# A new slot table for the software pipeline of an audio tower: projections, layer norm, shared networks and prefix sums in other slots

**Profiler page.** The page is one execution under the profiler, slowest core; times in us unless marked ns, Lnnn a source line. Parts: engine busy times, 40 slices in busy tenths (PEclk is TensorE's granted clock), DMA queues, the critical chain, the costliest instruction groups (busy, mean ns, idle before and its releaser), DMA issues. The chain is left out here.

```text
span 3258.1 us, 53064 instructions
## 1 busy us (share of the span) xinstructions
PE 2898.4 (89%) x14620; PEld 2323.4 (71%) x14620; DVE 1979.9 (61%) x7307; ACT 1609.2 (49%) x3130; POOL 904.1 (28%) x786
## 2 busy tenths in 40 slices
PE   7999688989999989999988999998989956999995
PEld 5888577777777777777777777777777744666563
DVE  3321677777777777777777777777777741222221
ACT  2210455555555555555555555555555523555553
POOL 0000111111211111122111112211111223888887
PEclk9999899999999999999999999999999977999998
DMA  5321400000000000000000000000000017888885
GB/s 170 123 102 67 140 19 21 15 15 15 20 17 16 24 15 15 15 18 20 15 21 19 15 15 16 20 17 17 22 15 15 15 33 200 187 191 184 177 188 98
DMA packets 140249, 189.70 MB, mean 58 GB/s; under 512 B 42896, under 2 KB 106896, under 8 KB 140048
## 3 DMA queue, kind: packets, MB, share of 16 engines
q1 hardware_dynamic: 73568, 152.45, 15.2%
q0 software_dynamic: 64896, 35.24, 8.0%
q10 hardware_dynamic: 1584, 0.15, 0.0%
HBM read 127.14 MB, written 62.51 MB: 58 GB/s over the span
## 5 line engine op out<-in xcount | busy, mean ns | idle before, releaser
L854 ACT ACTIVATE a<-bank,ntau 111x221 f32<-111x221 f32 (+1 forms) x1024 | 399.3, 442 | 626.8 <-DVE ntau L1018 619.0
L801 PE MATMUL bank<-at_full,v_full 111*128 111x222 f32 (+1 forms) x2048 | 518.1, 376 | 71.5 <-ACT at_full L875 71.0
L1002 DVE MAX8 cand<-bank 111x8 f32<-111x221 f32 (+1 forms) x1024 | 352.7, 386 | 368.2 <-PE bank L755 349.3
L755 PE MATMUL bank<-k_full,q_only 128*111 128x222 f32 (+1 forms) x2048 | 500.9, 369 | 2.7 <-ACT a L854 2.7
L801 PEld LDWEIGHTS bank<-at_full,v_full 111*128 111x128 f32 (+1 forms) x2048 | 368.8, 196 | 178.9 <-ACT at_full L875 161.9
L1495 POOL DMA_INDIRECT out_T<-yrow,ids x280 | 432.0, 1543 | 150.9 <-issue 83.9
L755 PEld LDWEIGHTS bank<-k_full,q_only 128*111 128x111 f32 (+1 forms) x2048 | 375.9, 184 | 41.6 <-issue 11.8
L1005 DVE MATCH_REPLACE8 z_rest<-cand,bank 111x221 f32<-111x221 f32 (+1 forms) x1024 | 379.8, 379 | 0.0
L1100 POOL DMA_INDIRECT bins<-xrow,slot_i x256 | 352.8, 1378 | 87.8 <-issue 74.8
L1009 DVE MAX8 cand<-z_rest 111x8 f32<-111x221 f32 (+1 forms) x1024 | 348.7, 382 | 37.5
L875 ACT ACTIVATE at_full<-bank 111x442 f32<-111x442 f32 x512 | 274.9, 537 | 195.5 <-PE bank L787 194.2
(11 more groups left out here) (199 smaller groups left out, 5082.3 us busy)
## 6 DMA issues: line engine op xcount, KB each, us to landing
wb<-wblk SPq DMA_DIRECT2D x70, 768.0 KB
raw<-in_xT SPq DMA_DIRECT2D x32, 792.0 KB, 5.9
xr<-bins SPq DMA_DIRECT2D x70, 288.0 KB, 2.9
h_scratch<-stage SPq DMA_DIRECT2D x8, 888.0 KB, 4.9
h_next<-h_scratch SPq DMA_DIRECT2D x32, 222.0 KB, 6.0
h_res<-h_scratch SPq DMA_DIRECT2D x32, 222.0 KB, 2.5
out_T<-brow SPq DMA_DIRECT2D x32, 222.0 KB
bins<-zrows SPq DMA_DIRECT2D x18, 288.0 KB, 2.1
```

Source lines behind the costliest of these rows:

```text
L755: last = nc.tensor.matmul(z[u % 2][0:NI[c], c * TP:(c + 1) * TP], q_only[j][p][:, q0:q0 + NI[c]], k_full[p][:, b * TP:(b + 1) * TP], start ...
L801: last = nc.tensor.matmul(y[:, b * TP:(b + 1) * TP], v_full[0:n, b, jc, cols], at_full[u % 2][0:n, jc, :], start=u == 0 and jc == 0, stop= ...
L854: last = nc.scalar.activation(a[u % 2][0:NI[c], c, 0:T], z[u % 2][0:NI[c], c * TP:c * TP + T], ACT.Relu, bias=ntau[0:NI[c], u, c:c + 1])
L1002: nc.vector.max(cd[0:NI[c], c, 0:8], zu[0:NI[c], c * TP:c * TP + T])
```

**Old kernel.**

| | before |
|---|---|
| median of 3 runs | 3258.58 us (3257.87 to 3258.88) |
| profiled execution | 3259.8 us, span 3258.1 us |
| TensorE matmul busy | 2898.4 us, 89% |
| VectorE busy | 1979.9 us, 61% |
| ScalarE busy | 1609.2 us, 49% |
| GpSimd busy | 904.1 us, 28% |
| 1000 to 1800 us: TensorE, VectorE, ScalarE busy | 727.61, 605.23, 439.36 of 800 us |
| 1000 to 1800 us: granted TensorE clock | 0.96 |

**Reference program.**

```python
def reference(x, ...):
    h = tok(x, W0, b0, pos0, W1, b1, pos1, W2, b2, pos2, scale_emb)   # 127 + 63 + 31 = 221 tokens
    h = h + attn(layernorm(h), W_qkv, W_out, b_out)
    h = h + ffn(layernorm(h), gate_w, gate_b, sw1, sb1, sw2, sb2, rw1, rb1, rw2, rb2)
    return h

def sparsemax(z):
    z_sorted = flip(sort(z)); cssv = cumsum(z_sorted)
    k = sum(1 + arange(1, n + 1) * z_sorted > cssv)
    tau = (cssv[k - 1] - 1) / k
    return maximum(z - tau, 0)

def attn(x):                      # 8 heads
    q, k, v = split(x @ W_qkv)
    return concat(sparsemax(q @ k.T * 64 ** -0.5) @ v) @ W_out + b_out

def ffn(t):                       # 2 shared networks, 8 experts, 2 chosen for each token
    shared = sum_n(gelu(t @ sw1[n].T + sb1[n]) @ sw2[n].T) + sb2.sum(0)
    top_v, top_i = top_k(softmax(t @ gate_w.T + gate_b), 2)
    routed = sum_e(cw[:, e] * (gelu(t @ rw1[e].T + rb1[e]) @ rw2[e].T + rb2[e]))
    return shared + routed
```

**Modification.** The table SHARED, the slots of the shared networks (UP_AT, and with it the down products three slots later), of the exponential, softmax, top 2, ids, combination and scatter are others, and `g_raw` has four buffers in place of two. All products and instructions stay the same in number and shape. The projections of later head pairs (part "h"), once spread over slots 2 to 18, are in slots 0 to 8. The second layer norm has its mean in slot 3 as before, its variance in slot 7 (was 5) and its spread in slot 9 (was 7); gate logits go from 9 to 11, the transposed rows from 11 to 13, and the first layer norm's mean from 13 to 12, variance 17 to 16, spread 19 to 18. The up products begin in slot 11 (was 9) and end in 25 (was 26); the prefix sums move from 15 to 20. The combination `acc` moves on VectorE from slot 31 to 29. The eight scatters go from the odd slots 17 to 31 to slots 22 to 29.

```diff
-SHARED = {2: [("q", 1, "h")], 3: [("mean2", 0, "f")], 4: [("k", 1, "h")], 5: [("var2", 0, "f")],
-          6: [("v", (0, 0, 1), "h")], 7: [("spread2", 0, "f")], 8: [("v", (0, 1, 1), "h")], 9: [("logits", 0, "f")],
-          10: [("q", 2, "h")], 11: [("xrow", 0, "f")], 12: [("k", 2, "h")], 13: [("mean", 0, "n")],
-          15: [("prefix", 0, "f"), ("v", (1, 0, 1), "h")], 16: [("q", 3, "h")], 17: [("var", 0, "n"), ("v", (1, 1, 1), "h")],
-          18: [("k", 3, "h")], 19: [("spread", 0, "n")],
-          22: [("v", (0, 0, 0), "n")], 24: [("v", (0, 1, 0), "n")], 26: [("q", 0, "n")],
-          28: [("k", 0, "n")], 29: [("v", (1, 0, 0), "n")], 31: [("v", (1, 1, 0), "n")], 33: [("base", 0, "f")]}
-UP_AT = {9: 0, 11: 1, 14: 2, 16: 3, 19: 4, 21: 5, 24: 6, 26: 7}
-EXP_AT, SOFTMAX_AT, TOP2_AT, IDS_AT = 10, 11, 13, 12
-COMBINE_AT = 31
+SHARED = {0: [("v", (0, 0, 1), "h")], 1: [("v", (0, 1, 1), "h")],
+          2: [("q", 1, "h"), ("v", (1, 0, 1), "h")], 3: [("mean2", 0, "f"), ("k", 1, "h")],
+          4: [("v", (1, 1, 1), "h")], 5: [("q", 2, "h")],
+          6: [("k", 2, "h"), ("q", 3, "h")], 7: [("var2", 0, "f")],
+          8: [("k", 3, "h")], 9: [("spread2", 0, "f")],
+          11: [("logits", 0, "f")], 12: [("mean", 0, "n")], 13: [("xrow", 0, "f")],
+          16: [("var", 0, "n")], 18: [("spread", 0, "n")], 20: [("prefix", 0, "f")],
+          22: [("v", (0, 0, 0), "n")], 26: [("q", 0, "n")], 27: [("v", (0, 1, 0), "n")],
+          29: [("k", 0, "n")], 30: [("v", (1, 0, 0), "n")], 31: [("v", (1, 1, 0), "n")],
+          33: [("base", 0, "f")]}
+UP_AT = {11: 0, 12: 1, 14: 2, 16: 3, 18: 4, 22: 5, 24: 6, 25: 7}
+EXP_AT, SOFTMAX_AT, TOP2_AT, IDS_AT = 12, 13, 15, 14
+COMBINE_AT = 29
 
 def scatter_at(s):
-    return (s - 17) // 2 if s % 2 and 17 <= s < 33 else None
+    return s - 22 if 22 <= s < 30 else None
...
-            g_raw = [sb(f"g_raw{r}", [P, NT]) for r in range(2)]
+            g_raw = [sb(f"g_raw{r}", [P, NT]) for r in range(4)]
...
-                last = nc.tensor.matmul(dn[:, 0:NT], ew_dn[:, d * P:(d + 1) * P], g_raw[d % 2][:],
+                last = nc.tensor.matmul(dn[:, 0:NT], ew_dn[:, d * P:(d + 1) * P], g_raw[d % 4][:],
...
-                        nc.scalar.activation(g_raw[d % 2][:], up[:, 0:NT], ACT.Gelu,
+                        nc.scalar.activation(g_raw[d % 4][:], up[:, 0:NT], ACT.Gelu,
```

**Estimate beforehand.** The prediction took the group loop to be bound by TensorE. Its terms, 4.4 + 1.3 - 2 = 3.7 us a group over about 32 groups, gave 118 us off 3258.6, so 3140 us, range 3060 to 3205.

**Outcome.** Slower: a run takes 0.9% more time than it did.

The changed kernel takes 3288.48 us (median of 4 runs, 3283.0 to 3289.9), the kernel before 3258.22 us. The ratio is 1.009 with a 95% interval of 1.0076 to 1.0104: about 30 us slower, where 118 us less was forecast. The two executions whose traces are read here took 3283.0 and 3259.8 us, 23.2 apart.

A forecast was written before the change was run, and what follows sets the result against it.

The forecast's parts named there:

- TensorE's four waits: Group loop: waits for the second norm's square, the combination, transposed rows and h2, 4.4 us a group, nearly all covered.
- removing them wins their length: Group loop: the 75.4 us of TensorE's waits over 17 groups counted as 4.4 us a group won.
- the clock: Group loop: with TensorE's idle time gone, about 1.3 us a group of the low clock's cost comes back.
- the waits given back: Slots 10, 11, 12, 24 and 25: new TensorE waits for x2's split and for gelus, 2 us a group.
- the wait for the copied attention changes little: Group loop: TensorE's waits for the copied attention, 28.5 us before, were said to change little.
- the price of the low clock: Group loop: clock at 0.78 behind the waits and 0.96 on average, costing some 2.8 us of work a group.
- the filler: Slots 0 to 8: seven projections there were to help cover nearly all of the 4.4 us a group.
- the slow side: Crowded slots 0 to 9: VectorE and ScalarE fall behind, 6.5 us new waits a group, low clock, about 3285 us; slower 0.07.

**Why the prediction was wrong.**

**The main cause.** The change took 4.4 us a group of waits from TensorE and made 5.4 us of others: its idle time rose from 6.4 to 7.6 us a group (1200 less 1093.38 busy over 16.7 groups, 1200 less 1073.03 over 16.6), and a somewhat higher clock took 0.8 of the 1.3 back. They come from the new table as a whole, since no half of it is slow by itself. With the ten later projections early and everything else as before the kernel took 3213.9 us; with everything else changed and the projections where they were, 3254.4; with both, 3288.5, against 3258.2 for the old kernel. The damage of the two together lies in slots 6 to 13. Moving one query projection out of slot 6 took 60 us off (3228.8 with it in slot 14), filling slot 10 with it 76 us (3212.1, below the old kernel). By stretch, in us a group, from the starts of the scores, with TensorE's waits of it in the middle of the loop in brackets:

| | before | changed | only the projections early | all but the projections changed |
|---|---|---|---|---|
| slots 0 to 8 | 16.8 (3.0) | 16.6 (1.5) | 17.9 (1.1) | 13.7 (2.9) |
| slots 8 to 14 | 14.0 (1.2) | 15.8 (2.6) | 13.0 (1.6) | 15.7 (2.5) |
| slot 14 to the next 0 | 41.0 (2.3) | 39.8 (3.3) | 39.4 (3.5) | 42.0 (2.7) |

The change wins 0.2 and 1.2 us outside slots 8 to 14 and loses 1.8 inside, though two projections have left them.

**Right: that TensorE's four waits would go.** The waits for the square, for `acc`, for the transposed rows and for h2, 75.4 us over 17 groups, are all absent from the changed trace.

**Wrong: that removing them wins their length.** This was the step that failed: 4.4 us a group was put down as won because the waits were TensorE's. A wait that is last in its place covers others that end just before it. With the combination put back behind the last threshold, the changed kernel took 3281.1 us instead of 3288.5, where the forecast's reading wanted about 45 us more (1.4 us a group for `acc`); the waits for `acc` and for a value's copy grew by 17.6 us and the one for the copied attention beside them shrank by 17.0 (55.6 to 38.6 us). Both hang on the threshold of the last unit. TensorE waits there 1.49 us now, in place of 1.46 and 0.39 before. The kernel before, then the changed one:

```profile
1488.15 0.66 PE L706 MATMUL bank<-ident,acc 128*111 128x128 f32 x4 [1.46 <-DVE acc L1054]
1489.20 1.85 PE L801 MATMUL bank<-at_full,v_full 111*128 111x222 f32 x4 [0.39 <-ACT at_full L875]
```

```profile
1499.64 1.02 PE L804 MATMUL bank<-at_full,v_full 111*128 111x222 f32 x4 [1.49 <-ACT at_full L878]
```

The square and h2 tell the same: with only the projections early their waits, 39.3 us over 17 groups, were gone, those for copies of attention and values grew by more than that (28.5 to 55.1, and 15.8 new), and TensorE was idle as long as before, 6.3 us a group against 6.4. What that kernel gained, 44 us, is the clock (0.99 for 0.96).

**Wrong in size: the waits given back.** The forecast had 2 us a group, for x2 and for the gelus, and said that the wait for the copied attention changes little. Measured over 17 groups were 17.8 us for x2 (of which 1.2 stood before), 13.4 for the gelus, 12.9 and 11.8 for the copies of a query and a value, 10.7 for the reciprocal root of the first norm, and 55.6 for the attention (28.5 before). Named ahead were x2 and the gelus, 1.8 us a group together, close to the 2 of the forecast. The other 3.7 were not.

- The attention: the gelu of the second up product stood ahead of the exponential, whose table load of 1.28 us then held the attention's copy, 1.51 us a group for TensorE. With a copy in place of the exponential, and so no table load, the kernel took 3237.2 us. With that up product one slot later it took 3260.2 us. The rest of the growth, 17.0 of 27.1 us, is the combination moved ahead of the last threshold, as above. The Trainium skill, "ScalarE: Activation LUTs", section "What ACT_TABLE_LOAD costs", gives 1283 ns for the load and adds about 1380 ns of drain for every switch. The trace agrees with the load (1.28 us) and shows no such drain: the exponential begins 0.01 us behind it.
- The copies: two banks take turns for all projections, and ScalarE empties them in program order, behind the ReLU of the slot, which waits for VectorE's threshold. So a third user close behind two others waits for that threshold. On the old table with early projections, a key projection moved from slot 8 to slot 5 made such a third user of the variance: a wait of 2.15 us and a kernel of 3366.0 us, 152 us more than with that key in slot 8. With all but the projections changed, the transposed rows were the third user behind a key and the first norm's mean, and waited 1.8 us a group.

**Wrong in half: the clock.** 1.3 us a group were to come back. The granted clock rose from 0.96 to 0.97 in the middle of the loop, and TensorE's busy time fell by some 0.8 us a group. The low stretches left slots 5 and 6 and came again behind the wait for x2 in slot 11. The Trainium skill, "TensorE: Matmul & The Clock Gate", section "What's actually happening", gives two levels for it, 1.2 and 2.4 GHz. The trace agrees: four products of the values took 1.83 us there and 0.92 elsewhere, and 0.62 over 4 us is a mixture of the two. Where one projection filled slot 10 the clock stayed at 1.00, TensorE's busy time was 62.5 us a group in place of 65.3 before, and every group but the last took 69.7 to 70.0 us. So the 2.8 us a group that the forecast gave as the price of the low clock was right, and it was all to be had.

**Missed altogether: the end of the loop.** The last scatter starts 48.1 us behind the last scores, from 42.7, and the experts start that much later: about 5 us once. Of the 5.4 us, 2.3 are there at the reciprocal root of the second norm, whose two products before it took 1.82 and 1.62 us for 0.98 and 0.91 before; 2.5 come up to the exponential, whose table load again stood behind the gelu of the second up product; only 0.6 come behind it, where the prefix sums are.

**Miscounted: the filler.** The forecast put seven projections into slots 0 to 8. The new table has ten there, six of which stood later before.

**Near by luck: the slow side.** The forecast named crowded slots 0 to 9 that keep the clock low, with 6.5 us of new waits, 3285 us and a chance of 0.07. The number was near, for other reasons: the new waits were 5.4 us, of which 1.5 lie in the crowded slots and the rest behind them, and the clock came back in part. The sum also counts the 1.3 us for the clock as won, against its own condition: 6.5 less 4.4 and 1.3 is 0.8 us a group. With the clock low it would be 2.1 us, about 3325 us.

**What stays open.** Which entry of the rest, second norm, up products or prefix sums, costs most once the projections are early was not tried one at a time. Slots 8 to 14 take 15.8 us in the changed kernel and 13.0 with only the projections moved, for nearly the same work; that is more than the 1.95 us by which their groups differ (72.16 and 70.21), and it is read from traces, not from a run. With the query projection moved from slot 6 to slot 14, 1.1 us a group were won in slots 0 to 8. Why the clock then fell in fewer groups (slots 8 to 14 took 0.6 us less on average, at nearly the same waits) stays open too.

**What to carry to other kernels.**

Before a wait on the profile is counted as won, look for the wait that ends just before it, and put it back alone in a run: it may be worth nothing. Place each filler by what the reader of its result does at that time, and count the users of a rotating buffer between two moments at which its reader is free, since one more than there are buffers cost a wait of 1.8 and of 2.15 us a group here. Keep a table load away from work that comes late, and look at the granted clock of the worst slots: here it fell, though not in every group, behind waits of 1.2 to 2.2 us, and cost up to 2.3 us each time. When a run gets faster, ask whether the waits or the clock gave it; with the projections alone moved it was the clock.

**What was not expected of the hardware.**

- A wait does not decide alone whether the clock falls. With the query projection in slot 14 the same slots, behind the same wait of 1.18 us, ran once at 1.00 and once at 0.52 and 0.63; groups of one kernel then differ by 2.3 us (69.76 and about 72.1). In the changed kernel they range from 70.7 to 73.5 us.
- One projection, about 0.85 us of work, moved by three to eight slots changed the time by 60 to 152 us over 32 groups, up to 4.8 us a group. In the largest case 2.15 us of that are a wait, and the low clock that follows it (0.64 over 4 us) costs about another 1.4, an estimate from those two numbers.
